# A recurrent layer with an int8-style FFN gate on 8 cores: the butterfly goes from VectorE to GpSimd, weight loads go first, and three pairs get another order

### What does this kernel compute?

```
xn = layernorm(x)                                    # x: 8 x 4096 x 2048, f32
s  = butterfly(xn @ W_b_rank @ W_b_state, A) @ W_c_rank @ W_c_model + D_vec * xn
     # butterfly: 8 levels of 2x2 mixes on 256 states; all linear, no step depends on the last
# FFN: rows of weight and of xn quantised to 127 steps by their largest absolute value
w_q = clip(round(W / w_scale));  x_q = clip(round(xn / x_scale))
g  = silu((x_q @ w_q.T) * x_scale * w_scale + bias)
out = x + s * g
```

### Which lines change?

GpSimd issues the first weight load ahead of the two small row loads, without waiting for the small matrices, and there are five staging buffers instead of four, the fifth in memory of its own. The butterfly runs on GpSimd, 5 instructions a level (four products and one sum), two levels ahead of each of the weight loads 5 to 8, and TensorE's part of the folding moves behind weight tiles 4 to 7. ScalarE's and VectorE's work on the first chunks moves by one weight tile. Behind the stage: VectorE evicts the last weight tile ahead of chunk 1's `yhalf`; the moments of chunk 5 go ahead of `silu(1)`, the row maxima, scalings and powers of chunks 4 and 5 go further forward; the sync queue issues the transpose of chunk 4 ahead of u load 6, and u load 6 and the transpose of chunk 5 in turn. From chunk 6 on the order is as before.

```diff
-NS = 4
+NS = 5
...
         @block.sync
+            sync.wait_ge(a_wq, NT)
             sync.wait_ge(p_wt, NT)
-            sync.wait_ge(a_wq, NT)
-            for a in range(0, C - 2, 2):
+            uload(4)
+            transpose(2)
+            transpose(3)
+            uload(5)
+            transpose(4)
+            uload(6)
+            transpose(5)
+            uload(7)
+            for a in range(4, C - 2, 2):
...
         @block.scalar
-            evict(4, wbsT[:], ffnps[:, 0:128].rearrange("p (a b) -> p a b", a=2))
-            evict(5, wsmT[:], ffnps[0:64, 512:640])
             scalar.wait_ge(d_cst, 7)
-            SUM = {1: 0, 3: 1, 8: 2, 14: 3}
+            SUM = {2: 0, 4: 1, 8: 2, 11: 3}
             for oc in range(NT):
...
                 if oc == 5:
+                    evict(4, wbsT[:], ffnps[:, 0:128].rearrange("p (a b) -> p a b", a=2))
+                if oc == 6:
+                    evict(5, wsmT[:], ffnps[0:64, 512:640])
+                if oc == 9:
                     evict(6, wcm16[:], ffnps[:])
...
             xnorm(2)
+            moments(5)
+            silu(1)
             xnorm(3)
             for a in range(2, C, 2):
                 zevict(a, 0)
-                silu(a - 1)
-                if a + 3 < C:
+                if a > 2:
+                    silu(a - 1)
+                if a > 2 and a + 3 < C:
                     moments(a + 3)
                 zevict(a + 1, 0)
-                if a + 4 < C:
+                if a > 2 and a + 4 < C:
                     moments(a + 4)
                 zevict(a, 1)
                 silu(a)
                 zevict(a + 1, 1)
+                if a == 2:
+                    moments(a + 4)
...
         @block.vector
-            vector.wait_ge(a_pre, 1)
-            vector.wait_ge(sm_ld, 32)
-            cur, nxt = wbsA, wbsB
-            for lvl in range(8):
-                s = 2 ** (7 - lvl)
-                vsrc = cur.ap().rearrange("p (nb two s) -> p nb two s", two=2, s=s)
-                vdst = nxt.ap().rearrange("p (nb two s) -> p nb two s", two=2, s=s)
-                for j in range(2):
-                    vector.tensor_scalar(out=vdst[:, :, j, :], in0=vsrc[:, :, 1, :],
-                                         scalar1=arep[:, 4 * lvl + 2 + j:4 * lvl + 3 + j],
-                                         scalar2=None, op0=ALU.mult).then_inc(d_bf, 1)
-                for j in range(2):
-                    vector.wait_ge(d_bf, 4 * lvl + 1 + j)
-                    vector.scalar_tensor_tensor(out=vdst[:, :, j, :], in0=vsrc[:, :, 0, :],
-                                                scalar=arep[:, 4 * lvl + j:4 * lvl + j + 1],
-                                                in1=vdst[:, :, j, :], op0=ALU.mult,
-                                                op1=ALU.add).then_inc(d_bf, 1)
-                vector.wait_ge(d_bf, 4 * lvl + 4)
-                cur, nxt = nxt, cur
...
-                if oc == 3:
+                if oc == 4:
                     rowmax(0)
-                if oc == 4:
+                if oc == 5:
                     scaled(0)
-                if oc == 5:
+                if oc == 6:
                     rowmax(1)
-                if oc == 6:
+                if oc == 7:
                     scaled(1)
...
             wback(NT - 1)
             yhalf(0, 0)
             wevict(NT - 2)
+            wevict(NT - 1)
+            rowmax(3)
+            scaled(2)
             yhalf(1, 0)
-            wevict(NT - 1)
-            scaled(2)
-            rowmax(3)
+            scaled(3)
             dterm(0)
-            scaled(3)
+            dterm(1)
             yhalf(0, 1)
             rowmax(4)
-            dterm(1)
             ssum(0)
             ssum(1)
             rnd(2)
             rnd(3)
+            scaled(4)
+            yhalf(1, 1)
             gate(0)
+            rowmax(5)
+            gate(1)
+            scaled(5)
             for a in range(2, C, 2):
                 b = a + 1
-                yhalf(a - 1, 1)
-                if a + 2 < C:
-                    scaled(a + 2)
-                gate(a - 1)
+                if a > 2:
+                    yhalf(a - 1, 1)
+                    if a + 2 < C:
+                        scaled(a + 2)
+                    gate(a - 1)
                 yhalf(a, 0)
-                if b + 2 < C:
+                if a > 2 and b + 2 < C:
                     rowmax(b + 2)
                 dterm(a)
-                if b + 2 < C:
+                if a > 2 and b + 2 < C:
                     scaled(b + 2)
...
         @block.tensor
             wtile(0)
             wtile(1)
             wtile(2)
+            wtile(3)
+            wtile(4)
+
+            tensor.wait_ge(g_bf, 40)
+            tensor.wait_ge(a_pre, 3)
+            tensor.transpose(ffnps[0:128, 0:64], wbsA[:, 0:128], ident[0:64, 0:64])
+            tensor.transpose(ffnps[0:128, 64:128], wbsA[:, 128:256],
+                             ident[0:64, 0:64]).then_inc(p_pre, 1)
+            wtile(5)
...
+            wtile(6)
 
             tensor.wait_ge(a_pre, 5)
             tensor.wait_ge(wcm_ld, 16)
             for og in range(4):
+                if og == 2:
+                    wtile(7)
...
         @block.gpsimd
+            wload(0)
...
-            gpsimd.wait_ge(sm_ld, 32)
-            wload(0)
-            wload(1)
-            wload(2)
-            wload(3)
+            for oc in range(1, NS):
+                wload(oc)
...
+            def butterfly(lvl):
+
+                cur, nxt = (wbsA, wbsB) if lvl % 2 == 0 else (wbsB, wbsA)
+                s = 2 ** (7 - lvl)
+                vsrc = cur.ap().rearrange("p (nb two s) -> p nb two s", two=2, s=s)
+                vdst = nxt.ap().rearrange("p (nb two s) -> p nb two s", two=2, s=s)
+                if lvl >= 1:
+                    gpsimd.wait_ge(g_bf, 5 * lvl)
+                vtmp = wbsC.ap().rearrange("p (nb two s) -> p nb two s", two=2, s=s)
+                for j in range(2):
+                    gpsimd.tensor_scalar(out=vdst[:, :, j, :], in0=vsrc[:, :, 0, :],
+                                         scalar1=arep[:, 4 * lvl + j:4 * lvl + j + 1],
+                                         scalar2=None, op0=ALU.mult).then_inc(g_bf, 1)
+                    gpsimd.tensor_scalar(out=vtmp[:, :, j, :], in0=vsrc[:, :, 1, :],
+                                         scalar1=arep[:, 4 * lvl + 2 + j:4 * lvl + 3 + j],
+                                         scalar2=None, op0=ALU.mult).then_inc(g_bf, 1)
+                gpsimd.wait_ge(g_bf, 5 * lvl + 4)
+                gpsimd.tensor_tensor(out=nxt[:], in0=nxt[:], in1=wbsC[:],
+                                     op=ALU.add).then_inc(g_bf, 1)
+
             gpsimd.wait_ge(d_cst, 7)
+            gpsimd.wait_ge(a_pre, 1)
+            gpsimd.wait_ge(sm_ld, 32)
             for oc in range(NS, NT):
+                if oc < NS + 4:
+                    butterfly(2 * (oc - NS))
+                    butterfly(2 * (oc - NS) + 1)
                 wload(oc)
-                if oc == 6:
+                if oc == 7:
                     power(0)
-                if oc == 8:
+                if oc == 9:
                     power(1)
                 if oc == 14:
                     power(2)
-            for a in range(0, C, 2):
-                if a >= 1:
-                    store(a - 1)
-                if a + 3 < C:
+            power(3)
+            power(4)
+            store(0)
+            power(5)
+            for a in range(2, C, 2):
+                store(a - 1)
+                if a > 2 and a + 3 < C:
                     power(a + 3)
```

More of the change, by code:

```diff
@@ L51, in build @@
         pes = ExitStack()
-        stg = [pes.enter_context(nc.sbuf_tensor(f"stg{i}", [128, D], F32)) for i in range(NS)]
+        stg = [pes.enter_context(nc.sbuf_tensor(f"stg{i}", [128, D], F32)) for i in range(NS - 1)]
         wq = pes.enter_context(nc.sbuf_tensor("wq", [128, 2, D], F16))
@@ L60, in build @@
         ub = [sb(f"ub{i}", [128, D]) for i in range(4)] + [uB4, uB5]
+        stg.append(sb(f"stg{NS - 1}", [128, D]))
         wT = sb("wT", [128, NT, D], F16)
@@ L82, in build @@
         wbsB = sb("wbsB", [64, 256])
+        wbsC = sb("wbsC", [64, 256])
         wbsT = sb("wbsT", [128, 2, 64])
@@ L107, in build @@
         d_cst = sem("d_cst")
-        d_bf = sem("d_bf")
         d_ws = sem("d_ws")
@@ L112, in build @@
         d_qm = sem("d_qm")
-        d_sm = sem("d_sm")
+        d_pw = sem("d_pw")
+        d_sc = sem("d_sc")
         d_v = sem("d_v")
@@ L139, in build @@
         g_iota = sem("g_iota")
+        g_bf = sem("g_bf")
         g_pow = sem("g_pow")
@@ L383, in rowmax @@
                                      scalar2=127.0 * 127.0 * EPS, op0=ALU.mult,
-                                     op1=ALU.add).then_inc(d_sm, 1)
+                                     op1=ALU.add).then_inc(d_pw, 1)
                 vector.wait_ge(d_qm, c + 1)
-                vector.wait_ge(d_sm, 4 * c + 1)
+                vector.wait_ge(d_pw, 2 * c + 1)
```

(33 more changed lines are left out.)

### Where does the old version spend its time?

How to read it: one execution, slowest core, us unless ns; L and a number is a source line. 1 busy time by engine, 2 the same in 40 slices (tenths; PEclk the granted TensorE clock), 3 DMA queues, 4 the chain that set the end, 5 groups by cost and what they waited for, 6 DMA issues and landing times.

```text
span 591.6 us, 8506 instructions; the slowest of 8 cores (582.2 to 591.6 us)
## 1 busy us (share of the span) xinstructions
PE 525.2 (89%) x2972; PEld 244.0 (41%) x2972; DVE 484.7 (82%) x539; ACT 377.2 (64%) x314; POOL 64.4 (11%) x86
## 2 busy tenths in 40 slices
PE   2273378899599999999999999999999999999995
PEld 0133344344244444444444444444444444444442
DVE  5589897698769898989898989898988888889566
ACT  3487868777456666666666666666767575855331
POOL 2011010101001010101010101010101010101000
PEclk9999989899799999999999999999999999999998
DMA  6988970448955555555555555556655555534113
GB/s 187 317 289 253 285 242 1 114 127 187 217 174 165 175 168 176 172 174 169 174 170 176 171 179 177 178 178 171 185 179 175 181 172 179 158 116 125 72 72 142
DMA packets 80971, 102.39 MB, mean 173 GB/s; under 512 B 70306, under 2 KB 70370, under 8 KB 70754
## 3 DMA queue, kind: packets, MB, share of 16 engines
q1 hardware_dynamic: 71680, 51.91, 34.0%
q0 software_dynamic: 6832, 49.29, 22.5%
q10 hardware_dynamic: 2418, 0.66, 0.5%
HBM read 51.53 MB, written 33.55 MB: 144 GB/s over the span
## 4 chain that ended last, share of the span: by engine, by line
PE 72%; DVE 10%; issue 7%; DMA 5%; ACT 4%; POOL 0%; DVEq 0%; ACTq 0%; POOLq 0%; SPq 0%
PE ffnps L608 67%; DVE wstat L359 3%; PE zps L590 3%; PE zps L572 3%; DMA ub<-u 2%; DVE stats L381 2%; DMA xT<-v 2%; ACT wq L214 2%; DVE wT L376 1%; DMA stg<-Wff 1%; DVE ub L441 1%; ACT q L234 1%; ACT wT L219 1%; DVE zs L438 1%; DMA wcrS<-Wcr 1%
## 5 line engine op out<-in xcount | busy, mean ns | idle before, releaser
L608 PE MATMUL ffnps<-wT,xT 128*128 128x512 f16 x2016 | 449.6, 382 | 0.0
L608 PEld LDWEIGHTS ffnps<-wT,xT 128*128 128x128 f16 x2016 | 194.4, 98 | 244.5 <-issue 20.9
L418 DVE SCALAR_TENSOR_TENSOR y<-ffnps,stats,brep 128x1024 f16<-128x1024 f32 x63 | 80.7, 1281 | 40.3 <-PE ffnps L608 40.3
L260 ACT ACTIVATE zs<-zps,stats 128x1024 f16<-128x1024 f32 x64 | 70.3, 1102 | 60.7 <-PE zps L590 54.3
L229 ACT ACTIVATE q<-ub 128x2048 f32<-128x2048 f32 x32 | 61.0, 1905 | 45.0 <-DVE stats L381 35.5
L245 ACT ACTIVATE xn<-v,stats 128x2048 f16<-128x2048 f16 x32 | 63.7, 1996 | 36.6 <-DVE zs L432 36.6
L441 DVE TENSOR_TENSOR ub<-zs,ub 128x2048 f32<-128x2048 f16 x31 | 71.1, 2292 | 3.2
L381 DVE TENSOR_REDUCE stats<-q 128x1 f32<-128x2048 f32 x32 | 72.9, 2278 | 0.0
L234 ACT ACTIVATE q<-ub,stats 128x2048 f32<-128x2048 f32 x32 | 64.0, 2001 | 2.6
L558 PE MATMUL tps<-ident,wq 128*128 128x128 f16 x256 | 25.0, 275 | 40.3 <-DVE wq L370 33.3
L266 ACT ACTIVATE y<-y 128x2048 f16<-128x2048 f16 x31 | 59.1, 1905 | 0.5 <-DVE y L418 0.5
(11 more groups left out here) (66 smaller groups left out, 207.8 us busy)
## 6 DMA issues: line engine op xcount, KB each, us to landing
ub<-u SPq DMA_DIRECT2D x32, 1024.0 KB, 5.8
out<-ub POOLq DMA_DIRECT2D x31, 1024.0 KB, 4.7
stg<-Wff POOLq DMA_DIRECT2D x16, 1024.0 KB, 7.0
wbrS<-Wbr ACTq DMA_DIRECT2D x1, 512.0 KB, 4.9
ub<-Wcm SPq DMA_DIRECT2D x1, 512.0 KB, 22.5
xT<-v SPq DMA_TRANSPOSE x32, 4.4
out<-ub SPq DMA_DIRECT2D x1, 512.0 KB, 2.9
out<-ub SPq DMA_DIRECT2D x2, 256.0 KB, 2.4
```

Source lines behind the costliest of these rows:

```text
L260: scalar.activation(out=zs[:, c % 2, h * 1024:(h + 1) * 1024], in_=zps[:, (c % 2) * 1024:(c % 2 + 1) * 1024], func=ACT.Identity, scale=st( ...
L418: vector.scalar_tensor_tensor(out=y16[:, c % 2, h * 1024:(h + 1) * 1024], in0=ffnps[:, b * 1024:(b + 1) * 1024], scalar=st(c, XS), in1=bre ...
L608: mm = tensor.matmul(ffnps[:, (2 * b + k) * 512:(2 * b + k + 1) * 512], xT[:, c % NX, t, :], wT[:, t, (2 * h + k) * 512:(2 * h + k + 1) * ...
```

### How fast was the old version?

| what | value |
|---|---|
| time, median of 3 runs | 591.98 us (590.66 to 592.25) |
| profiled execution: time, span of its slowest core (6) | 593.19 us, 591.6 us |
| spans of the 8 cores | 587.3, 583.5, 582.2, 588.9, 583.0, 590.4, 591.6, 584.0 us |
| busy share of the span: TensorE, VectorE, ScalarE, GpSimd | 89%, 82%, 64%, 11% |
| chain that ended last: share of FFN matmuls (L608) | 67% |
| first and last weight reduce (L359) start | 14.74 and 95.00 us |
| first u load issued (it waits for the first weight tile) | 12.60 us |
| ninth weight load issued | 47.34 us |
| starts of late weight reduces | 82.96, 86.97, 90.99, 95.00 us |
| last weight eviction on VectorE (L376) starts | 107.94 us |

### Faster or slower?

The edit cost 2.6% of the run time.

| kernel | median | ratio to the kernel before, 95% interval |
|---|---|---|
| before | 592.12 us | |
| after | 608.88 us | 1.0257 (1.0226 to 1.0288) |

The change makes the kernel 2.6% slower. One run of four was in a slower state for either kernel (684.9 and 645.05 us): the medians count it, the ratio does not, and without it they are 591.98 and 607.48 us. The profiled execution took 606.32 us, the span of its slowest core (5) is 604.8 us. The cores fall into two groups: 589.5 to 590.4 us (0, 2, 4, 6) and 600.1 to 604.8 us (1, 3, 5, 7).

What follows compares the result with a forecast made beforehand. From 155 us on the kernel is bound by TensorE, which the change leaves alone; savings in the weight stage and first pairs behind it: 5 + 2.5 + 6.1 + 2.0 = 15.6 us, so 576 us, range 568 to 584 us.

Steps and rivals of the forecast that it cites:

- the weight stage gets 5 us shorter: Weight stage: VectorE's first weight tile starts up to 6.7 us earlier, of which 5 us was taken as saved.
- ScalarE's wait for the first u tile: Weight stage: a 5.58 us wait, to 25.32 us, expected to keep part of the earlier start from arriving.
- 10.6 us behind the stage: Behind the weight stage: the saving from two TensorE waits, 2.5 and 6.1 us, and a slow FFN half, 2.0 us.
- the wait for the last eviction: Behind the weight stage: TensorE's 2.5 us wait for the last weight eviction should go.
- the wait for the transposed tiles of chunks 4 and 5: Behind the weight stage: TensorE's 6.1 us wait for these tiles should go.
- the slow FFN half: Behind the wait for chunks 4 and 5: an FFN half of 9.02 instead of 7.01 us, 2.0 us to save.
- The rival: 40 butterfly instructions on GpSimd at 1.60 us each, ninth weight load 23 us later: 604 us; chance of slower 0.04.

### Why was the prediction wrong?

**Outcome and main cause.** The forecast was 576 us, the kernel took 608.88 us. The main cause is what stands ahead of one weight load in GpSimd's in-order list. Behind weight load 7 (counted from 0) comes the power of chunk 0, which waits for VectorE (11.55 us idle, to 46.15 us); behind it come the last two butterfly levels, and only then weight load 8. Load 8 thus left at 54.78 us although ScalarE had freed its buffer at about 39 us, the DMA engines moved 65 GB/s between 45 and 60 us where the kernel before moved 249, and the loads then went out in a bunch just as the transpose of chunk 1 was issued (65.42 us). That transpose took 34.7 us to land instead of 7.6, u load 3 27.2 us instead of 9.8, the weight loads issued behind 76 us about 26 us instead of some 7, and TensorE stood still for 21.1 us. With the power one place later, and nothing else touched, the kernel took 591.2 us, about 17 us less; with the butterfly taken off GpSimd, so that the load stands behind the power alone, 590.79 us; with a hold of that kind (the power of chunk 1 two places earlier) put into a kernel of 582.25 us that had neither the butterfly on GpSimd nor the fifth buffer nor early loads, it took 597.94 us, 15.7 us more.

**The step that failed: the weight stage gets 5 us shorter.** The forecast took the start of VectorE's first weight tile as a gain that the stage keeps, less ScalarE's wait for the first u tile. The start came as forecast (8.70 instead of 14.74 us, the tile landing near 8 us), but the gain was gone at the second tile, at 20.10 instead of 17.49 us: the DMA engines were already full there (0.98 to 1.02 of their time between 15 and 30 us before), and VectorE waited 22.8 us for weight tiles on core 5 where it had waited for none on core 6. That the earlier start only spread the same transfers is the likely reason, not a shown one. Two later runs show how little the start itself is worth: in the changed kernel with the butterfly back on VectorE the first tile starts at 18.06 us, in the one with the power one place later at 8.36 us, and the fifth at 40.86 and 40.91 us. So nothing was left of the 5 us, but that alone cost little: at the twelfth tile the stage was 2.3 us behind (80.01 against 77.73 us). The rest came at the last four tiles, behind the held loads; VectorE's last reduce started at 121.40 instead of 95.00 us, 26 us behind. The sum priced VectorE's part of the stage and put the waits in GpSimd's list at nothing: it did not ask when each load could leave, nor what stood ahead of it.

**The step that was right: 10.6 us behind the stage.** The forecast added the wait for the last eviction (2.5 us), the wait for the transposed tiles of chunks 4 and 5 (6.1 us) and the slow FFN half (2.0 us). With the new order of work alone the kernel took 582.25 us beside 591.93 us, 9.7 us less. The changed kernel has this gain too: its wait there is 1.0 us and the FFN half takes 7.01 us. It is only smaller than what the weight stage lost.

**The rival came near for a wrong reason.** The strongest way to slower was put at 604 us: butterfly instructions of 1.60 us each, which hold the ninth weight load back by 23 us. The place was right, the size and the mechanism were not. The products took 0.60 us as a rule (0.28 us on VectorE before), and the ninth load (load 8) left 7.4 us later than before, not 23. Two levels took about 7 us of GpSimd, which by itself would have let load 8 leave near 41.6 us (34.00 + 0.6 + 7.0, an estimate from this trace); with the power out of the way it left at 42.34 us. What the loads lost was time behind an instruction that waited for another engine, and the price came less from load 8 itself than from what the bunch met: the transpose, u load 3 and the next weight loads all landed late. That the total came within 5 us of the forecast rival's 604 us is luck. With the butterfly back on VectorE the time was 590.79 us, no better than with it on GpSimd and the power moved.

On the price of GpSimd, the Trainium skill, GPSIMD Engine Reference, 4.1 Engine selection, puts two-input elementwise work at about half of VectorE's speed and one-input work at roughly line rate. Here the measurement differs: the one-input products (64 x 128, f32) took 0.60 us on GpSimd and 0.28 us on VectorE, a factor of two for them as well. On the hold, the Trainium skill, DMA: Bandwidth & Descriptors, Anatomy of one DMA, says that any wait on a semaphore happens on the issuing sequencer ahead of the dispatch and that the DMA engines only consume their queues. The trace agrees: GpSimd waited 11.55 us for VectorE ahead of the power, loads 8 and 9 were issued only at 54.78 us, as the last butterfly sum ended (54.12 us and 0.72 us long), and from 45 to 54.8 us the DMA engines were busy for 0.07 to 0.09 of the time.

**What else cost.** Chunk 3's sum stands three weight tiles earlier in ScalarE's list, while its u load leaves later (79.47 instead of 63.08 us, since it waits for the folded matrix, which now comes at weight tile 9), and landed only at 106.6 us. With the power one place later this cost 4.6 us: putting the sum back at tile 14 took the time from 591.2 to 586.62 us. Between that and the 582.25 us of the new order of work alone, 4.4 us are left for the rest of the change to the weight stage. On the slowest core TensorE still waits 7.3 us for transposed tiles there, and 4.5 us are lost between the twelfth and the thirteenth weight tile; VectorE's 22.8 us of waits for the first tiles leave it only 1.9 us behind at the twelfth. No run isolates these. Moving the u loads behind the fourth weight tile in the changed kernel gave nothing (607.64 us).

**Open.** Why a transpose that meets a bunch of weight loads takes 35 us, and why the DMA engines then move 111 GB/s at a busy share of 1.15, is not settled; the runs show only that it goes with the bunch, on some cores more than on others. Nor is it shown how the loss splits between the transpose, u load 3 and the late weight loads: on core 5 the chain that ended last runs through u load 3, which landed 6 us after the transposed tiles.

### What carries over to other kernels?

An engine that issues DMAs holds every load behind whatever its list waits for, so before putting work or a wait between loads, write down for each load when its buffer comes free and what stands ahead of it. A late load can cost more than its own delay, where it lands on other traffic: here a transpose on another queue took 27 us longer on the slowest core beside loads that left 7 us later in a bunch. And where the DMA engines are full from the start, an earlier first load buys little: here one tile's head start was gone at the next tile.

### What was not expected of the hardware?

A DMA transpose of one 128 x 2048 f16 tile, 4.5 to 7.6 us from issue to landing beside evenly spaced 1 MB weight loads on core 6 before (up to 16.6 us on the eight cores), took up to 34.7 us after a pause and a bunch of those loads, and up to 37.2 us in the kernel with only the hold. In the stretch where that happened, 75 to 90 us on core 5 after, the engines showed a busy share of 1.15 and moved 111 GB/s, a third of the 330 GB/s of the stretch before.
